# A chained attention and expert kernel: k's low part made before the third group's maxima, and slots that gather their rows from a table by token

### Which function is being tuned?

```python
gate = jax.nn.sigmoid(out @ gate_w + gate_b)
attn = out * gate @ out_w
x = _ln(src + attn, n1_g, n1_b)
xr = x.reshape(-1, d)
logits = xr @ moe_gate_w + moe_gate_b
top_v, top_i = jax.lax.top_k(logits, 2)
wts = jax.nn.softmax(top_v, axis=-1)
chosen = jnp.max(top_i, axis=-1)
def expert(W1, B1, G, Bt, W2, B2, rsc):
    hh = xr @ W1 + B1
    hh = jax.nn.gelu(_ln(hh, G, Bt), approximate=False)
    return (hh @ W2 + B2) * rsc + xr
...
moe = sel * jnp.sum(wts, axis=-1, keepdims=True)
return _ln(x + moe.reshape(b, s, d), n2_g, n2_b)
...
x = _layernorm(x + _L0_ffn_ref(x, ...), axis=-1)
```

### Which lines change?

In the attentions VectorE makes k's low part before the maxima of group 2 instead of after. In the scaled attention, both row halves go to a DRAM table indexed by token: the normed row (stored in any case) and the residual plus the second norm's bias, which GpSimd adds, one 128x256 operation per block. `routing` no longer loads and scatters rows. It finds slot and row of each token with comparisons, builds one-hot matrices, and 16 accumulated matmuls turn them into the token number and weight of every slot row. `slots` gathers its rows from the table with an indirect DMA that GpSimd issues, four slots ahead; ScalarE makes xw, xpb is gone, and the powers and the last normalisation stand in another order. The zero fill of the old list is gone.

```diff
                     if l and l.stage == SCALED:
                         residual(l)
-                    if a:
-                        row_max(a, 2)
                     if p:
                         ...
                         dve.tensor_tensor(kparts[:, :, 1, :], qk[:, 1], kparts[:, :, 0, :].bitcast(F32), ALU.subtract).then_inc(klow_kept, 1)
+                    if a:
+                        row_max(a, 2)
...
+                    if p and p.stage == SCALED:
+                        wait(pool, tp_stored[p.p], 16 * p.half)
+                        pool.tensor_tensor(tp[p.p][:], x_in(p), n2b[:], ALU.add).then_inc(tp_made, 1)
...
-                        pool.dma_start(routed.rearrange("(s p) r -> p s r", p=P),
-                                       fill[:].unsqueeze(1).broadcast_to([P, SLOTS, ROW])).then_inc(filled, 16)
...
@@ routing
-                    link(dve.tensor_copy(posu[:], post[:]))
-                    dve.tensor_copy(rows[:, :, 2 * D:ROW], meta[:]).then_inc(row_meta, 1)
+                    by_slot = lambda a: a[:].unsqueeze(2).broadcast_to([P, NB, SLOTS])
+                    link(dve.tensor_tensor(reached[:], post[:].unsqueeze(2).broadcast_to([P, NB, SLOTS + 1]),
+                                           tilefirst[:].unsqueeze(1).broadcast_to([P, NB, SLOTS + 1]), ALU.is_ge))
+                    link(dve.tensor_reduce(reach[:], reached[:], AX.X, ALU.add))
+                    link(dve.scalar_tensor_tensor(rowpos[:], reach[:], -float(P), post[:], ALU.mult, ALU.add))
+                    link(dve.tensor_tensor(tilehot[:], reached[:, :, 0:SLOTS], reached[:, :, 1:SLOTS + 1], ALU.subtract))
+                    link(dve.tensor_tensor(passing[:, :, 0, :], tilehot[:], by_slot(tokenback), ALU.mult))
+                    link(dve.tensor_tensor(passing[:, :, 1, :], tilehot[:], by_slot(wtok), ALU.mult))
+                    for g in range(NGR):
+                        b = slice(g * GB, (g + 1) * GB)
+                        dve.tensor_tensor(rowhot[:, b, :], rowback[:].unsqueeze(1).broadcast_to([P, GB, P]),
+                                          rowpos[:, b].unsqueeze(2).broadcast_to([P, GB, P]), ALU.is_equal).then_inc(r_rowhot, 1)
...
+                    dve.wait_ge(r_inverse, 1)
+                    dve.tensor_scalar(gather_from[:], bank[2][:, 0:SLOTS], float(TOK), float(TOK - 1), ALU.add, ALU.min)
+                    dve.tensor_scalar(scatter_to[:], bank[2][:, 0:SLOTS], float(TOK), None, ALU.add)
+                    dve.tensor_copy(wsum[:], bank[2][:, SLOTS:2 * SLOTS])
+                    dve.tensor_scalar(w1[:], bank[2][:, SLOTS:2 * SLOTS], 1.0, None, ALU.add)
...
-                    pool.tensor_copy(rows[:, :, D:2 * D], x2[:]).then_inc(x2_copied, 1)
...
                     for b in range(NB):
-                        pool.indirect_dma_start(out=routed[:, :], out_offset=bass.IndirectOffsetOnAxis(ap=posu[:, b:b + 1], axis=0),
-                                                in_=rows[:, b, :], in_offset=None).then_inc(row_sent, 16)
+                        pe.wait_ge(r_rowhot, b // GB + 1)
+                        ins = pe.matmul(bank[2][:, 0:2 * SLOTS], rowhot[:, b, :], passing[:, b].rearrange("p a s -> p (a s)"),
+                                        start=b == 0, stop=b == NB - 1)
...
@@ slots, sync
-                        sp.dma_start(rowt[i][:], routed[bass.ds(n * P, P), :]).then_inc(t_loaded[i], 16)
@@ slots, gpsimd
+                    def gather(n):
+                        wait(pool, t_end, (n - 4) * 5 + 2)
+                        pool.indirect_dma_start(out=rowt[n % 4][:], out_offset=None, in_=table[:, :],
+                                                in_offset=bass.IndirectOffsetOnAxis(ap=gather_from[:, n:n + 1], axis=0)).then_inc(t_gathered[n % 4], 16)
...
-                            pool.tensor_scalar(w1[:], wsum, 1.0, None, ALU.add).then_inc(t_w1, 1)
...
-                            pool.tensor_scalar(xw[:], x1r, w1[:], None, ALU.mult).then_inc(t_xb, 1)
-                            wait(pool, t_end, n * 5 - 3)
-                            pool.tensor_tensor(xpb[:], rowt[i][:, D:2 * D], n2b[:], ALU.add).then_inc(t_xb, 1)
+                        if d and d[0] + 4 < SLOTS:
+                            gather(d[0] + 4)
@@ slots, scalar
+                            act.wait_ge(t_gathered[i], turn * 16 + 16)
+                            act.wait_ge(t_y, n * 5 + (Y_C - 3))
+                            act.activation(xw[:], rowt[i][:, 0:D], ACT.Copy, scale=w1[:, n:n + 1]).then_inc(t_xw, 1)
```

More of the change, by code:

```diff
@@ L53 @@
 FIRST_SPLIT = 3
-ROW = 2 * D + 4
 EPS = 1e-5
@@ L95, in dram @@
             return nc.dram_tensor(name, shape, dt).ap()
-        xr = dram("xr_dram", [NB, P, D])
+        table = dram("table_dram", [TOK, 2 * D])
+        table_of = table.rearrange("(b p) d -> b p d", p=P)
         x3_rows = dram("x3_dram", [TOK, D])
         x3 = x3_rows.rearrange("(b p) d -> b p d", p=P)
-        routed = dram("routed_dram", [SLOTS * P, ROW])
         bias_parts = dram("bias_parts_dram", [E, 2, HID + D])
@@ L104, in program @@
         X_IN = {CAUSAL: t["x"], ROTARY: x3, CROSS: x4}
-        X_OUT = {SCALED: xr, ROTARY: x4}
+        X_OUT = {SCALED: table_of[:, :, 0:D], ROTARY: x4}
         LOADED_BEFORE = {CAUSAL: 0, ROTARY: 1, CROSS: 2}
@@ L153, in program @@
         keepmask = sb_routed("keepmask", [P, E, NB])
+        tilefirst = sb_routed("tilefirst", [P, SLOTS + 1])
+        rowback = sb_routed("rowback", [P, P])
+        tokenback = sb_routed("tokenback", [P, NB])
         masks_loaded = sem("masks_loaded")
@@ L222, in program @@
         e_number = sem("e_number")
-        r_loaded = [sem(f"r_loaded_{g}") for g in range(NGR)]
+        tp_made = sem("tp_made")
+        tp_stored = [sem(f"tp_stored_{i}") for i in range(2)]
         r_xT_made = sem("r_xT_made")
@@ L232, in program @@
         r_rank = sem("r_rank")
-        r_meta = sem("r_meta")
-        fill_step = sem("fill_step")
-        filled = sem("filled")
+        r_rowhot = sem("r_rowhot")
+        r_inverse = sem("r_inverse")
         bias_loaded = sem("bias_loaded")
@@ L238, in program @@
         bias_stored = sem("bias_stored")
-        x2_copied = sem("x2_copied")
-        row_meta = sem("row_meta")
-        row_sent = sem("row_sent")
         t_loaded = [sem(f"t_loaded_{i}") for i in range(4)]
@@ L256, in program @@
         t_shift = sem("t_shift")
-        t_w1 = sem("t_w1")
-        t_xb = sem("t_xb")
+        t_gathered = [sem(f"t_gathered_{i}") for i in range(4)]
+        t_xw = sem("t_xw")
         t_rs1, t_rs2, t_rs3 = (sem(f"t_rs{i}") for i in (1, 2, 3))
@@ L291, in program @@
         later_consts = [(wqkv[:, SCALED:], t["wqkv"][:, SCALED:]), (wo[:, SCALED:], t["wo"][:, SCALED:]), (cosb[:], t["cos"]), (sinb[:], t["sin"]),
-                        (gatew[:], t["gatew"]), (wlog[:], t["wlog"]), (w7r[:], t["w7r"]), (ones[:], t["ones"]), (lower[:], t["lower"])]
+                        (gatew[:], t["gatew"]), (wlog[:], t["wlog"]), (w7r[:], t["w7r"]), (ones[:], t["ones"]), (lower[:], t["lower"]),
+                        (tokenback[:], t["tokenback"])]
         later_rows = [(bqkv[:, 1, :], t["b_qkv3"]), (bout[:, 2, :], t["b_o2"]), (bout[:, 3, :], t["b_o3"]), (scalew[:], t["scale_w"]),
@@ L296, in program @@
                       (iotas[:].rearrange("p e b -> p (e b)"), t["iotas"]), (slotn[:].rearrange("p s e -> p (s e)"), t["slotn"]),
-                      (keepmask[:].rearrange("p e b -> p (e b)"), t["keepmask"])]
+                      (keepmask[:].rearrange("p e b -> p (e b)"), t["keepmask"]),
+                      (tilefirst[:], t["tilefirst"]), (rowback[:], t["rowback"])]
         later = later_consts + [(dst, src.partition_broadcast(P)) for dst, src in later_rows]
@@ L355, in attention @@
                 xrT = sb("xrT", [P, KT, P])
+                tp = [sb(f"tp_{i}", [P, D]) for i in range(2)]
             qk = sb("qk", [P, 2, H, DK])
@@ L385, in attention @@
             if stages[0] == CAUSAL:
-                fill = sb("fill", [P, ROW])
                 bias, biash, biasl = (sb(n, [E, HID + D], dt) for n, dt in (("bias", F32), ("biash", F32R), ("biasl", F32R)))
@@ L413, in attention_sp @@
                     a, b = at(stages, i), at(stages, i + 4)
+                    if a.stage == SCALED:
+                        sp.wait_ge(tp_made, a.b + 1)
+                        sp.dma_start(table_of[a.b][:, D:2 * D], tp[a.p][:]).then_inc(tp_stored[a.p], 16)
                     if b and b.stage in X_IN:
@@ L419, in attention_sp @@
                 wait(sp, big_loaded, prefetched[0])
+                if stages[0] == SCALED:
+                    for i in range(2):
+                        sp.wait_ge(tp_stored[i], 16 * (NB // 2))
                 if stages[0] in X_OUT:
@@ L822, in attention_pool @@
                             pool.tensor_tensor(low, raw, high.bitcast(F32), ALU.subtract).then_inc(f_wlo, 1)
[L823 to L826, removed]
                     if stages[0] == CAUSAL and i == 5:
```

(100 more changed lines are left out.)

### What does the profiler show before the change?

The page is one execution under the profiler, slowest core; times in us unless marked ns, Lnnn a source line. Parts: engine busy times, 40 slices in busy tenths (PEclk is TensorE's granted clock), DMA queues, the critical chain, the costliest instruction groups (busy, mean ns, idle before and its releaser), DMA issues. The chain is left out here.

```text
span 1646.0 us, 30021 instructions
## 1 busy us (share of the span) xinstructions
PE 1479.2 (90%) x9760; PEld 1114.0 (68%) x9761; DVE 1182.6 (72%) x2546; ACT 789.0 (48%) x2100; POOL 426.3 (26%) x523
## 2 busy tenths in 40 slices
PE   7999989999999969999916888499999999889997
PEld 4666679899898856677613444266666777678886
DVE  5888854545545568888733766499999999857777
ACT  5677731221212237777502333367767777633331
POOL 2222131101011012222244777234522222100000
PEclk9999989999999989999957999699999999989999
DMA  5420010100000040000032121200000100000000
GB/s 181 133 109 16 1 43 22 36 3 29 22 25 13 0 204 8 11 11 11 14 125 75 54 64 45 111 15 20 27 22 25 29 21 16 2 1 14 1 14 26
DMA packets 37252, 65.81 MB, mean 40 GB/s; under 512 B 8068, under 2 KB 26501, under 8 KB 36364
## 3 DMA queue, kind: packets, MB, share of 16 engines
q1 hardware_dynamic: 33164, 51.82, 9.5%
q0 software_dynamic: 3968, 12.48, 2.0%
HBM read 45.54 MB, written 19.66 MB: 40 GB/s over the span
## 5 line engine op out<-in xcount | busy, mean ns | idle before, releaser
L588 ACT ACTIVATE probs<-bank,negmax 128x128 f32<-128x128 f32 x1024 | 289.2, 386 | 76.2 <-DVE negmax L754 76.2
L798 POOL TENSOR_TENSOR qlow<-qk,qhigh 128x512 fp32r<-128x512 f32 x64 | 82.0, 1281 | 510.6 <-ACT qhigh L635 510.6
L998 ACT ACTIVATE hid_high<-bank 128x512 fp32r<-128x512 f32 x128 | 76.7, 599 | 273.8 <-PE bank L953 273.8
L1028 DVE SCALAR_TENSOR_TENSOR hid_low<-bank,hid_high 128x512 fp32r<-128x512 f32 x128 | 87.7, 689 | 140.3 <-ACT hid_high L998 137.8
L754 DVE TENSOR_REDUCE negmax<-bank 128x4 f32<-128x512 f32 x256 | 171.1, 683 | 15.8 <-PE bank L562 15.7
L750 DVE COPY probsT<-bank 128x512 f32<-128x512 f32 x256 | 169.6, 684 | 14.1 <-PE bank L447 12.3
L447 PE MATMUL bank<-ident,probs 128*128 128x128 f32 x1024 | 150.3, 280 | 0.0
L967 PE MATMUL bank<-wb_high,hid_high 128*128 128x256 f32 x512 | 144.3, 282 | 0.0
L969 PE MATMUL bank<-wb_high,hid_low 128*128 128x256 f32 x512 | 144.2, 282 | 0.0
L968 PE MATMUL bank<-wb_low,hid_high 128*128 128x256 f32 x512 | 144.0, 281 | 0.0
L561 PE MATMUL bank<-kdiag,qhT 128*128 128x512 f32 x256 | 130.2, 509 | 1.3 <-ACT probs L588 1.2
(11 more groups left out here) (273 smaller groups left out, 3438.9 us busy)
## 6 DMA issues: line engine op xcount, KB each, us to landing
routed_dram<-fill POOLq DMA_DIRECT2D x1, 5934.0 KB, 21.0
t_row<-routed_dram SPq DMA_DIRECT2D x23, 258.0 KB
w_raw<-in_wa SPq DMA_DIRECT2D x8, 512.0 KB, 3.2
w_raw<-in_wb SPq DMA_DIRECT2D x8, 512.0 KB, 3.2
wa<-in_wa SPq DMA_DIRECT2D x1, 4096.0 KB, 12.2
wb<-in_wb SPq DMA_DIRECT2D x1, 4096.0 KB, 22.4
x<-x_dram SPq DMA_DIRECT2D x32, 128.0 KB, 2.0
wqkv<-in_wqkv SPq DMA_DIRECT2D x1, 2304.0 KB, 8.3
```

What stands on the lines that cost most here:

```text
L588: ins = act.activation(probs[g][:, r, :], SB[g % 2][:, r * P:(r + 1) * P], ACT.Exp, bias=negmax[:, g, r:r + 1])
```

### How fast was the old version?

| what | value |
|---|---|
| median of 3 runs | 1645.96 us (1643.52 to 1647.15) |
| profiled execution | 1647.79 us, span 1646.0 us |
| TensorE busy | 1479.2 us, 90% of the span |
| VectorE busy | 1182.6 us, 72% |
| ScalarE busy | 789.0 us, 48% |
| GpSimd busy | 426.3 us, 26% |
| VectorE maxima of a group (128x512) | 256 of 683 ns |
| VectorE copy of probsT (128x512) | 256 of 684 ns |
| routed_dram<-fill | one transfer, 5934.0 KB |

### What was expected?

TensorE was taken to set the pace overall, but to stand still for 33 us at routing. Routing 19, slots 14 and attentions 3 us sum to 36 us, giving 1610 us, with 1594 to 1624 us holding it 8 times in 10.

### Faster or slower?

Run time went down by 2.6%.

The changed kernel takes 1603.21 us (median of 3 runs, 1602.17 to 1603.76) against 1645.96 us before: 42.75 us less, a ratio of 0.974 with a 95% interval of 0.972 to 0.9759.

| stretch | before | after | difference |
|---|---|---|---|
| start to the dense experts' last high-part matmul | 586.6 us | 587.9 us | +1.3 |
| scaled attention, to the first addition of routing | 247.8 | 245.7 | -2.1 |
| routing, to the first slot transposes | 42.0 | 26.1 | -15.9 |
| slots, to the last scatter | 163.0 | 146.4 | -16.6 |
| rotary and cross attention, to the last experts' first copy | 406.2 | 395.5 | -10.7 |

What follows compares the result with a forecast made beforehand.

Steps and rivals of the forecast that it cites:

- routing: Between scaled attention and slots: one-hot matmuls and one gather replace the 27.9 us scatter path; with the first addition 19 us saved.
- slots: Slot steps: GpSimd loses 1.9 us per slot and gains a 1 us gather; 0.6 us times 23, 14 us saved.
- attentions: Attention blocks: TensorE waited 8.5 us for k's low part; making it 0.7 us earlier gives back perhaps 3 us.
- six linked VectorE operations: New routing: operations on up to 384 elements, estimated at 0.5 us each, so 3 us.
- four comparisons: New routing: the comparisons take 2.5 us.
- the passage to the slots and one gather: End of new routing: passing to the slots' block and one gather that must land, 5 us.
- the rest of the matmuls and the four small conversions (2 us): New routing, listed after the comparisons: remaining matmuls and four small conversions together take 2 us.
- The first addition of routing: Routing's start: the addition, 3.73 us beside GpSimd's 128x4096 copy, should fall to 0.3 us, 3.4 us saved.
- The feared late gather: Slots: late gathers cost 3 us in each of 23 steps, 69 us against 22 saved, 1693 us; slower has chance 0.03.
- The zero fill: The old list's fill ran beside compute, so removing it is worth nothing.

### Why the total was forecast well, and which of its terms missed

The 42.75 us have three causes. Routing no longer loads, copies and scatters the rows (15.9 us less between its first addition and the first slot transposes). The slots' steps and their end are shorter (16.6 us less). And in the attentions VectorE's subtraction for k's low part is no longer held up by a GpSimd operation that runs beside it: it takes 415 ns instead of 1158, and with this part of the change alone the old kernel took 11.5 us less. With the old position of k's low part put back in the changed kernel, routing and slots alone gave 31.2 us, so the parts add up within their intervals.

**The total.** The forecast of 1610 us (1594 to 1624) was 6.8 us above the measured 1603.21. That is closer than its terms were, and partly luck, because misses in both directions cancelled: routing was forecast at 19 us and gave 15.9, slots 14 and gave 16.6, attentions 3 and gave 11.5.

**Routing: the mechanism held, one term was too small.** Forecast were 3 us for six linked VectorE operations (measured 3.1, from 842.97 to 846.05 us), 2.5 us for four comparisons (2.50) and 5 us for the passage to the slots and one gather (5.3, from 854.44 to 859.70 us). The term that failed is "the rest of the matmuls and the four small conversions (2 us)", which let the matmuls run almost wholly beside the comparisons. From the end of the comparisons at 848.58 us to the end of the conversions at 854.44 us pass 5.9 us. The 16 matmuls appear as 32 passes of 46 columns and take 7.06 us, 0.22 us a pass, at a granted clock of 0.50, which is the 1.2 GHz level; TensorE had stood still for 7.8 us before them. They outlast the comparisons that feed them by 5.3 us.

**The first addition of routing: right, and now shown.** Forecast was 3.4 us from removing GpSimd's copy beside it. It fell from 3.73 to 0.29 us; with GpSimd's copy replaced by a memset of equal length in the old kernel, the addition took 0.29 us and the kernel 3.3 us less.

**Slots: near in size, by two misses that cancel, and shown only in part.** The forecast was that relieving GpSimd of 1.9 us a slot for a gather of 1 us brings the average step from 6.5 to 5.9 us, 14 us over 23 slots. No row has the 6.5. From the first to the last transposes the average step went from 6.25 to 5.78 us, 10.5 us over 22 steps. The other 6.1 us come from the stage's end, which the sum left out: from the last transposes to the last scatter 25.4 us passed before and 19.3 after. TensorE's clock gave 1.8 us of these: the last slot's second product took 3.77 us before, at a granted clock of 0.50 (1.2 GHz), and 1.99 us after, as at the 2.4 GHz level. Over the whole stage the clock differs little, 0.93 before and 0.95 after.

What held the old steps is read from the trace. In the 90 us from 895 to 985 us VectorE waited 16.9 us, in 14 steps, for GpSimd's power for the last norm, which stood behind 1.9 us of other GpSimd work; TensorE waited 7.5 us for the last of a slot's three loads, which start only when VectorE has read the buffer's old row. In the changed kernel the first is gone, and in place of the second TensorE waited 1.7 us for gathers over all steps behind the first. That GpSimd's time matters is shown: with two operations of together 1.6 us per slot put back in the changed kernel, new order and unrolled loops kept, the transposes spanned 140.8 us again (137.6 before, 127.1 after) and the kernel took 1617.32 us. But it paid there through later gathers and not through the old wait. That the reordering is not the cause is shown too: with the last normalisation and the scatter back in their old places and GpSimd relieved, the transposes spanned 128.3 us, though VectorE waited 14.3 us for the power in the same 90 us. One more difference was never tried alone: the transposes now wait for the gather only, and no longer for the loads of bias and parameters. How much of the 10.5 us is the relief of GpSimd and how much is this stays open.

**The feared late gather did not come.** The strongest way to a slower kernel was a gather that lands late in each of 23 steps. From issue to landing it takes 3.2 to 4.8 us, but it is asked for 3.5 us before its transposes, in steps of 5.5 us: one issued at 953.72 us was used at 957.22 us without a wait. The room is thin, though. Behind the first slot, TensorE waited 1.7 us in all for gathers; when two more operations stood ahead of the issue on GpSimd, it waited 14.6 us.

**Attentions: this step missed, by nearly four times, and by its reason.** The forecast took TensorE's 8.5 us of waiting for k's low part as the bound, and expected 3 us from having that part 0.7 us sooner. But k's low part is not the last thing that the next transposes wait for: behind its own come those of q's parts and of the attention result (att), and for att TensorE waited 16.5 us in the same trace. With k's low part moved alone the gain was 11.5 us. TensorE's wait for it fell by 2.9 us, but the agreement with the 3 us forecast is luck, as that wait fell by 2.6 us with nothing moved and only GpSimd's operation delayed. What happened is that the subtraction became shorter, from a median of 1158 ns to 415 ns in 64 blocks. In its old place it started behind GpSimd's operation for q's low part (qlow), which reads two SBUF tiles, and in one block of the cross attention it finished 0.28 us after it. Ahead of qlow it takes its own 0.41 us. VectorE's later work of the block then came sooner: TensorE's wait for att fell from 16.5 to 6.4 us. The proof is the old kernel in which the order stayed and qlow only waited until k's low part was made: subtraction 415 ns, 13.5 us faster than before. The place in the order paid nothing that can be measured; not starting behind qlow paid all. TensorE's clock is no rival: in the rotary and cross attention it was busy 372.0 us before and 371.3 after, at a granted clock of 0.97 both times, so the 10.7 us by which that stretch became shorter are waiting that went away. The figures were in the trace of before, in the minimum and median of one operation (414 and 1158 ns) that was read only for who waited for it.

This is the case that the Trainium skill describes in "SBUF — State Buffer", section "Who interferes with whom": a VectorE instruction with two SBUF inputs contends with a GpSimd instruction that reads SBUF, and not with one that only writes it. The traces agree with both halves: the subtraction took 1158 ns behind qlow against 415 ns ahead of it, and the first addition of routing 3.73 us beside a copy against 0.29 us beside a memset. The same section says that on trn2 `tensor_reduce` never contends; the maxima beside qlow take 0.68 us, as they do elsewhere, but they read PSUM, so they do not test it on an SBUF input.

**The zero fill.** It was forecast to be worth nothing, and the stretch from the start to the end of the dense experts got no shorter (587.9 us against 586.6). Why it is longer was not tried and stays open: the moved subtraction should have helped there too, and with that alone the stretch took 585.5 us. Part of the difference is TensorE's wait for the first loads of the input, 11.2 us in the changed kernel, 10.4 before, and 8.6 with the subtraction moved alone.

### What carries over to other kernels?

Look at the spread of one operation's duration before asking who waits for it: a median far above the minimum of the same shape means that it shares something with a neighbour, and here putting that right was worth 11.5 to 13.5 us, where 3 us were expected from the position. Where VectorE has an operation with two SBUF inputs, start it ahead of a GpSimd operation that reads SBUF, and let VectorE's work on PSUM run beside that one, as the maxima did here; a wait on GpSimd did as well as a new order. When a stage's engines hand small results to and fro, ask what each of them does between the hand-overs. Issue an indirect gather a step ahead and before other work of its engine: with 1.6 us of work ahead of it, it cost 14 us here.

### What did the runs show of the hardware that was not expected?

- VectorE's two-input subtraction of 128x256 took 0.41 us alone and 1.30 us when it began 0.26 us into a GpSimd operation of 1.28 us that reads SBUF: it ended 0.28 us after GpSimd's. By these figures at most 0.13 us of its 0.41 us of work can have been done beside GpSimd's (an estimate).
- In the other direction GpSimd lost little: qlow, its operation for q's low part, had a median of 1282 ns when it started first and 1360 ns when VectorE's subtraction was already running.
- An fp32 matmul of 46 columns appears as two passes of 0.22 us each at a granted clock of 0.50; sixteen such small products cost 7.06 us after a standstill, 2.8 times the 2.50 us of the comparisons that make their operands.
- A gather of 128 rows of 2 KB occupies GpSimd for 0.95 to 1.11 us and lands 3.2 to 4.8 us after its issue.
